# Causal attention with exact row maxima: the four diagonal 128 x 128 maxima of a head group in one PSUM bank

**Profile.** How to read it: one execution, slowest core, us unless ns; L and a number is a source line. 1 busy time by engine, 2 the same in 40 slices (tenths; PEclk the granted TensorE clock), 3 DMA queues, 4 the chain that set the end, 5 groups by cost and what they waited for, 6 DMA issues and landing times.

```text
span 808.9 us, 14257 instructions
## 1 busy us (share of the span) xinstructions
PE 793.1 (98%) x4987; PEld 470.3 (58%) x4987; DVE 596.6 (74%) x1817; ACT 410.8 (51%) x862; POOL 336.2 (42%) x347
## 2 busy tenths in 40 slices
PE   7999999999999999999999999999999999999998
PEld 3676454544456645656656655565666556465675
DVE  6869888698988757686796856769487777769313
ACT  4523545564655645555464554636365463556462
POOL 4494249346451175559142228728702013122120
PEclk9999999999999999999999999999999999999999
DMA  7962615232517362241343516143060544310021
GB/s 265 281 172 79 173 54 170 94 93 94 170 55 173 105 175 88 95 124 73 84 141 88 139 53 186 64 133 119 2 207 17 130 97 111 88 36 20 3 78 53
DMA packets 66358, 88.60 MB, mean 110 GB/s; under 512 B 7360, under 2 KB 34880, under 8 KB 66288
## 3 DMA queue, kind: packets, MB, share of 16 engines
q1 hardware_dynamic: 66288, 87.70, 37.2%
HBM read 49.71 MB, written 37.98 MB: 108 GB/s over the span
## 4 chain that ended last, share of the span: by engine, by line
PE 91%; ACT 5%; DVE 2%; issue 1%; DMA 1%; SPq 0%; ACTq 0%; DVEq 0%
PE o_bank L1254 16%; PE banks L1175 15%; PE banks L1147 14%; PE banks L1163 14%; PE banks L1236 14%; PE banks L1121 7%; ACT probs L1044 4%; PE banks L1130 4%; PE banks L1202 3%; PE banks L1240 2%; DVE banks L1455 1%; PE banks L1111 1%; DMA bqk_sb<-in_bk 1%; DVE part_max L1452 0%; PE banks L1152 0%
## 5 line engine op out<-in xcount | busy, mean ns | idle before, releaser
L1044 ACT ACTIVATE probs<-banks 128x512 f32<-128x512 f32 (+1 forms) x608 | 309.5, 583 | 268.5 <-PE banks L1240 142.9
L1236 PE MATMUL banks<-q_st,k_st 99*128 99x512 bf16 (+3 forms) x768 | 209.1, 327 | 4.9 <-ACT probs L1044 1.4
L1175 PE MATMUL banks<-k_st,q_st 96*128 96x512 bf16 (+3 forms) x768 | 210.9, 327 | 0.4 <-DVE row_max L1455 0.3
L1452 DVE TENSOR_REDUCE part_max<-banks 128x1 f32<-128x512 f32 x256 | 159.4, 677 | 8.8 <-PE banks L1175 8.5
L1455 DVE CUSTOM_DVE_ANT_0 banks<-banks,tri,part_max 128x512 f32<-128x512 f32 (+3 forms) x256 | 128.2, 554 | 49.3 <-PE banks L1175 49.2
L1455 DVE CUSTOM_DVE_ANT_0 banks<-banks,tri 128x512 f32<-128x512 f32 (+3 forms) x256 | 118.9, 515 | 29.5 <-PE banks L1175 29.0
L1147 PE MATMUL banks<-xnT,w_sb 128*128 128x256 f32 x512 | 134.0, 385 | 0.6 <-ACT probs L1044 0.3
L1254 PE MATMUL o_bank<-probs,v_sb 128*17 128x512 f32 (+3 forms) x1536 | 133.2, 487 | 0.1
L903 POOL TENSOR_TENSOR hT<-hT,gates 128x512 f32<-128x512 f32 x48 | 55.5, 1158 | 160.4 <-ACT hT L1030 139.9
L1163 PE MATMUL banks<-w_sb,hT 128*128 128x256 f32 x512 | 120.8, 381 | 0.0
L1175 PEld LDWEIGHTS banks<-k_st,q_st 96*128 96x128 bf16 x768 | 71.8, 97 | 75.2 <-issue 18.2
(11 more groups left out here) (103 smaller groups left out, 753.2 us busy)
## 6 DMA issues: line engine op xcount, KB each, us to landing
term_scratch<-pieces SPq DMA_DIRECT2D x84, 256.0 KB, 2.9
q_st<-term_scratch SPq DMA_DIRECT2D x16, 768.0 KB, 5.9
k_st<-term_scratch SPq DMA_DIRECT2D x16, 768.0 KB, 8.5
y_scratch<-o_norm SPq DMA_DIRECT2D x31, 256.0 KB, 2.4
gates<-gate_scratch SPq DMA_DIRECT2D x24, 256.0 KB, 6.3
acc<-in_x SPq DMA_DIRECT2D x8, 512.0 KB, 3.8
rope_sb<-y_scratch SPq DMA_DIRECT2D x15, 256.0 KB
out<-acc SPq DMA_DIRECT2D x7, 512.0 KB, 2.9
```

Source lines behind the costliest of these rows:

```text
L1044: nc.scalar.activation(probs[:, h:h + shared(k), PROBS_AT[u]:PROBS_AT[u] + w], bank, ACT.Exp, scale=SCALE).then_inc(s_out, 1)
L1175: nc.tensor.matmul(bank[:, 0:w], q_st[0:KROWS, at, h, i * P:(i + 1) * P], k_st[0:KROWS, at, h, c * HALF:c * HALF + w], start=True, stop=Tr ...
L1236: last = nc.tensor.matmul(bank[:, i], k_st[0:SROWS, at, h + i, j * P:(j + 1) * P], q_st[0:SROWS, at, h + i, q0:q0 + w], start=(i == 0), st ...
L1452: ins = nc.vector.tensor_reduce(part_max[:, h, at:at + 1], bank[:, 0:w], AX.X, ALU.max)
```

**Old kernel.**

| what | value |
| --- | --- |
| time, median of 3 executions | 811.6 us (811.57 to 813.07) |
| the profiled execution: time, span in the profile | 810.76 us, 808.9 us |
| TensorE matmul busy | 793.1 us (98%), 4987 instructions |
| VectorE busy | 596.6 us (74%), 1817 instructions |
| ScalarE busy | 410.8 us (51%) |
| GpSimd busy | 336.2 us (42%) |
| granted TensorE clock | 9 tenths or more in every slice |

**Computes.**

```python
att = jnp.einsum('bhqd,bhkd->bhqk', q, k) / scale
mask = jnp.tril(jnp.ones((t, t), dtype=bool))
att = jnp.where(mask, att, -jnp.inf)
att = jax.nn.softmax(att, axis=-1)
y = jnp.einsum('bhqk,bhkd->bhqd', att, v)
...
x = x + attention(xn) + ffn(xn)     # the ffn keeps 4 of 16 blocks of hidden units per token
```

**Change tried.** The 128-wide max units (two of the twelve: queries 0 to 127 with keys 0 to 127, and queries 512 to 639 with keys 512 to 639) are now done for four heads at once. TensorE writes four 128 x 128 squares side by side into one bank, with one wait and one signal. VectorE adds the triangle to all four in place in PSUM, waits for that to be written, and takes four maxima in one reduction; in the second half a small third operation joins them with the maxima of the keys before. Before, each head had a bank of its own and one fused add-and-max operation, followed by the read of its accumulator. In `arrange()` the shared unit costs VectorE 3000 or 3300 ticks in place of four times 480 or 630.

```diff
+SHARED_MAX = [GH if w == P else 1 for i, c, w in MAXU]
...
-    maxima = [("max", n, j) for n in range(GROUPS) for j in range(NU * GH)]
+    maxima = [("max", n, j) for n in range(GROUPS) for j in range(NU * GH) if j % SHARED_MAX[j // GH] == 0]
...
     def do_max():
...
-        read(what, fill(what, w), 5 * w // 2 + (160 if i > 3 and c == 0 else 310))
+        heads += SHARED_MAX[k]
+        if SHARED_MAX[k] > 1:
+            read(what, fill(what, HALF), 3000 if c == 0 else 3300)
+        else:
+            read(what, fill(what, w), 5 * w // 2 + (160 if i > 3 and c == 0 else 310))
...
     def max_ready():
-        return maxed < len(maxima) and maxed < scored + AHEAD and may_fill("max")
+        return maxed < len(maxima) and heads < scored + AHEAD and may_fill("max")
...
-                nc.tensor.matmul(bank[:, 0:w], q_st[0:KROWS, at, h, i * P:(i + 1) * P],
-                                 k_st[0:KROWS, at, h, c * HALF:c * HALF + w], start=True, stop=True).then_inc(m_fill, 1)
+                bank = bank[:, 0:SHARED_MAX[k] * w].rearrange("p (h w) -> p h w", w=w)
+                for d in range(SHARED_MAX[k]):
+                    last = nc.tensor.matmul(bank[:, d], q_st[0:KROWS, at, h + d, i * P:(i + 1) * P],
+                                            k_st[0:KROWS, at, h + d, c * HALF:c * HALF + w], start=(d == 0),
+                                            stop=(d == SHARED_MAX[k] - 1))
+                last.then_inc(m_fill, 1)
...
                 bank = filled("max", n, k * GH + h)
+                if SHARED_MAX[k] > 1:
+                    squares = bank.rearrange("p (h w) -> p h w", w=P)
+                    link(nc.vector.tensor_tensor(squares, squares, tri[:, None, HALF - P:].broadcast_to([P, GH, P]), ALU.add))
+                    to = row_max[:, n % 2, half, :, at]
+                    ins = nc.vector.tensor_reduce(to, squares, AX.X, ALU.max)
+                    if half:
+                        link(ins)
+                        ins = nc.vector.tensor_tensor(to, to, part_max[:, :, at], ALU.max)
+                    ins.then_inc(m_out, 1)
+                    return
```

More of the change, by code:

```diff
@@ L242, in arrange @@
     ready = {"scalar": 0, "vector": 0}
-    maxima = [("max", n, j) for n in range(GROUPS) for j in range(NU * GH)]
-    scored, maxed, summed, exps, begun = 0, 0, 0, {}, False
+    maxima = [("max", n, j) for n in range(GROUPS) for j in range(NU * GH) if j % SHARED_MAX[j // GH] == 0]
+    scored, maxed, heads, summed, exps, begun = 0, 0, 0, 0, {}, False
     placed, chores = {}, []
@@ L291, in do_max @@
     def do_max():
-        nonlocal maxed, wide
+        nonlocal maxed, heads, wide
         what = maxima[maxed]
-        i, c, w = MAXU[what[2] // GH]
+        k = what[2] // GH
+        i, c, w = MAXU[k]
         order.append(what)
@@ L297, in do_max @@
         maxed += 1
-        read(what, fill(what, w), 5 * w // 2 + (160 if i > 3 and c == 0 else 310))
-        n, k = (maxed - 1) // (NU * GH), (maxed - 1) % (NU * GH) + 1
+        heads += SHARED_MAX[k]
[3 more added lines that the diff above has]
+            read(what, fill(what, w), 5 * w // 2 + (160 if i > 3 and c == 0 else 310))
+        n, k = (heads - 1) // (NU * GH), (heads - 1) % (NU * GH) + 1
         if k in (4 * GH, NU * GH):
@@ L427, in arrange @@
     works = ffn(0, 0, 1) + hid(0, 1, *range(FB)) + ffn(0, 2, 3)
-    while maxed < 16 or not score_ready(0, 0):
+    while heads < 16 or not score_ready(0, 0):
         pump()
@@ L916, in split_maxima @@
                     pool.wait_ge(pad_set, 6)
-                pool.wait_ge(m_out, M_COUNT["max", n, (NU if half else 4) * GH - 1])
+                pool.wait_ge(m_out, M_COUNT["max", n, ((NU if half else 4) - 1) * GH])
                 if n:
@@ L1447, in max_unit @@
                 if c == 1:
-                    dve.wait_ge(m_out, M_COUNT["max", n, (4 + at) * GH + h])
+                    dve.wait_ge(m_out, M_COUNT["max", n, (4 + at) * GH + h + SHARED_MAX[k] - 1])
                 bank = filled("max", n, k * GH + h)
+                if SHARED_MAX[k] > 1:
[8 more added lines that the diff above has]
+                    return
                 to = row_max[:, n % 2, half, h, at:at + 1]
```

**Outcome.** The kernel needs nearly the same time, 0.26% less.

The change makes the kernel a little faster: 809.07 us, the median of 12 executions (808.2 to 810.71), against 811.24 us before (12 executions). The ratio is 0.9974, with a 95% interval of 0.9966 to 0.9983, so the gain is about 2.2 us. The profiled execution after has a span of 806.7 us, against 808.9 us.

The account below looks back on a forecast made before the run. TensorE was taken to bound the kernel, busy for 98% of the span. The sum was 811.6 + 1.3 (VectorE) - 1 (fewer fills and banks) = about 812 us, between 807.5 and 816.5 us.

Parts of the forecast that it names:

- loss on VectorE: Longer VectorE work at the 32 shared units, mostly vanishing in idle time; enters the sum as 1.3 us slower.
- fewer fills and banks: Fewer PSUM bank fills and banks used by the 128-wide max units; put at about 1 us faster.
- the strongest to the other side: TensorE meets fewer full banks among narrow diagonal units: 0.2 us at 32 places, 806 us; chance of over 0.2% faster 0.30.
- VectorE's loss per unit: Each of 32 shared units costs VectorE 0.4 us more than four fused operations, 13 us over the kernel.
- a tenth: Share of VectorE's 13 us that may show, where VectorE holds banks TensorE wants next: about 1 us.
- The new order "by some us either way": Everything behind the shared units gets a new order, which can move the time by some us either way.
- TensorE's columns: Left as they are; four 128-wide squares back to back take 0.39 us, with no extra time for weights.

**Why the prediction was wrong.**

The kernel took 809.07 us, against 811.24 us before. The forecast was 812 us, about 0.3 us more than before, from a loss on VectorE (1.3 us) and a gain from fewer banks (1 us). The time lies within the stated range, but the kernel went the other way: it is faster beyond doubt (ratio 0.9974, 0.9966 to 0.9983).

**The main cause.** The gain is the shared bank: 96 fills of PSUM banks fewer in the kernel (32 shared units, three banks less each). With the order of all other work kept as before, the shared unit put in, and only the banks chosen anew by the same rule, the kernel took 809.8 us against 811.2, ratio 0.9979 (0.9971 to 0.9988). With the new order kept and each shared unit taken apart into four banks, it took 817.2 us. On TensorE, which works in order and stands still when its next bank is full, work that came into a bank last used by a narrow maximum was late by 3.8 us before and 1.4 us after, and work that came into a bank last used by a score unit by 23.3 and 20.4 us (sums over the kernel, from the starts in the traces).

**The step that failed** is the term "fewer fills and banks, which I put at about 1 us". No row had a price for it; it was set as large as the loss beside it. Measured with VectorE's operations left fused as before, the shared bank with its order brings 5.3 us (805.9 us against 811.2). The forecast named this way as the strongest to the other side, 0.2 us at each of 32 places and an end at 806 us. By 5.3 / 32 it is 0.17 us at each place, and the kernel without the slower form did end at 805.9 us. The mechanism was seen and its size was put far too low. What could have been read beforehand is that the weight loads of the score units waited 72 times for ScalarE to give back a bank, 25.0 us in all (19.1 us and 56 times after): a sign that banks were scarce.

**VectorE's loss per unit was about right.** Forecast were 1.0 and 1.15 us before, 1.4 and 1.6 us after, and 13 us more in the kernel. Measured were 1.37 and 1.63 us at two places, 1.23 us for four fused operations of the second half on the shared bank, and 10.3 us of busy time between the kernel after and the same kernel with four fused operations (604.1 and 593.8 us). The page of before and after shows only 7.5 us, probably since isolated fused operations have ends that count as busy.

**How much of it shows was mis-sized.** The forecast let a tenth appear in the end, 1.3 us, since VectorE has 210 us idle. With only the form of VectorE's operations put back to fused, the kernel went from 809.07 to 805.88 us, 3.2 us; among executions with a mean granted clock of 1.0 alone it is 2.7 us, about a quarter of 10.3. So both terms were too small, and the gain by more: 5.3 us in place of 1, against a loss of about 3 in place of 1.3. Idle time in sum does not help where VectorE has little. From 200 to 250 us (PE, PEld, DVE, ACT, POOL busy us with counts, clock, DMA share, GB/s) the kernel after shows

```profile
200.00:250.00 50.00, 46.85 (x343) 26.01 (x341) 47.10 (x164) 27.34 (x65) 25.19 (x25) 1.00 0.37 106
```

with VectorE busy for 47.1 of 50 us (46.5 in this stretch before) and TensorE's lowest share away from the two ends of the kernel. From 50 to 250 us VectorE is busy for 86% in the kernel after, from 300 to 750 us for 75%. The starts in the traces put 2.8 us of late TensorE work between the two forms, and 1.9 us of them fall in the first 275 us, a third of the span. That fits, but no run shows that VectorE's load there is the reason.

The Trainium skill's page "Perfetto Trace Analysis", section "Optimizing Scalar/DVE Operations", says that grouping into larger operations can improve throughput if the engine is saturated. VectorE is busy for 75% of the span here and close to saturated only in stretches, and grouping made it slower: the four operations that were grouped had fused the add and the maximum, and the group needs two passes over the same 512 columns with a wait between them, so it is longer by about 0.4 us (1.37 against 1.0 us; 1.63 against 1.23 us).

**The new order "by some us either way"** was right as a width but is not the cause. A higher charge alone, with all operations as before, gave another order and 813.3 us, 2 us slower. With the shared unit, the old order (banks chosen anew) and the new one took 809.8 and 809.1 us, with intervals that overlap.

**TensorE's columns** cost nothing new, as forecast: four 128-wide matmuls in a row took 0.39 us in the kernel after, the end of the last included.

What stays open: a shared unit also saves three waits and three signals on TensorE. No run takes these away alone, so the 5.3 us are those of the bank with its waits. The old order with one bank and fused operations was not run either, so how much of the 5.3 us the order adds is not shown. And a mere rearrangement moves the time by some 2 us, as the higher charge did, so the size of the gain may in part be luck of the arrangement; that sharing gained in both orders speaks against that for its sign.

**What to carry to other kernels.**

When engines hand each other work through a few PSUM banks in a fixed order, count bank fills as a cost of their own: packing four narrow results into one bank, in an order made for it, gained 5.3 us of 811 although TensorE's columns stayed the same. Keep the consumer's cheapest form while doing so; here one reduction for four heads looked like less work but needed a second pass and a wait, and gave about 3 us back. And when a unit that holds a bank gets longer, choose the banks behind it again: the same units in the same order took 821.9 us with the old banks and 809.8 us with new ones.

**What the runs showed of the hardware.**

A wait of VectorE for its own operation, written with a semaphore, costs time: in the kernel after, the reduction of 512 columns lasted 0.61 us from its start to the start of the next operation where that one did not wait for it (299.06 to 299.67, and in 14 of 16 units) and 0.73 us where the next one waited for it (in all 16 units; from 282.17 to 282.89 in one). Each such wait costs about 0.12 us here. The in-place add shows the same: 0.73 to 0.77 us to the start of the reduction that waits for it, against 0.60 us for the late mask (VectorE's in-place add of the triangle to some score units, of the same shape) where the next operation followed without waiting for it (0.64 us where that was a fused one). So by an estimate from these distances, roughly half of the 0.4 us that a shared unit loses on VectorE is waiting and not the second pass; no run leaves the waits out.

The Trainium skill's page "VectorE: DVE Perf Modes", section "The DRAIN you can't avoid", reports for eight copies that a semaphore after each costs nothing extra. No run here repeats those copies; for these operations on PSUM, each waited for by the next, the measured distances above do differ.

The granted clock is not the same in every execution. In the profiled execution of the kernel with the old order, the shared unit and banks chosen anew (809.8 us), it fell to the lower of its two levels, 1.2 GHz, for a part of the stretch from 200 to 250 us, so that its mean there is 0.97 (PE, PEld, DVE, ACT, POOL busy us with counts, clock, DMA share, GB/s):

```profile
200.00:250.00 50.00, 47.46 (x336) 26.42 (x337) 45.33 (x159) 27.48 (x65) 22.09 (x24) 0.97 0.38 111
```

Eight of the twelve executions of that kernel had a mean of 0.998 (median 810.0 us), the other four 1.0 (808.9 us).

Less surprising but worth its number: the choice of banks alone, with the order and the operations the same, was worth 12 us (821.9 us with the banks of the kernel before, 809.8 us with banks chosen for the shared unit).
